# The seam between stages 3 and 4 of a four-stage transformer layer: a second row buffer, an earlier tile plan, pads on two queues, later waits

### What is the reference?

```python
x = x + xattn(_layernorm(x), ctx_512, ...)     # stage 1
x = x + attn(_layernorm(x), ...)               # stages 2 (scores) and 3 (values)
x = x + ffn(_layernorm(x), ...)                # stages 3 (routing, shared expert) and 4 (experts)

def ffn(x, rms_weight, router_w, w_gate, w_up, w_down, sw_gate, sw_up, sw_down):
    h = _rmsnorm(x, rms_weight)
    ht = h.reshape(-1, d)
    probs = jax.nn.softmax(ht @ router_w, axis=-1)
    topv, topi = jax.lax.top_k(probs, 2)
    topv = topv / jnp.sum(topv, axis=-1, keepdims=True)
    w_dense = jnp.zeros((t, 8)).at[jnp.arange(t)[:, None], topi].set(topv)
    g = jnp.einsum('td,edf->tef', ht, w_gate)
    u = jnp.einsum('td,edf->tef', ht, w_up)
    eo = jnp.einsum('tef,efd->ted', jax.nn.silu(g) * u, w_down)
    moe = jnp.einsum('te,ted->td', w_dense, eo)
    sh = jax.nn.silu(ht @ sw_gate) * (ht @ sw_up) @ sw_down
    return (moe + sh).reshape(b, s, d)
```

### What was edited?

- The last group's normalised rows go to `last_rows` instead of `h`. That is the room of the second kept buffer (`xb`), now wide enough for full rows. Its base sums are made in place in `x2`, with no copy, and its logits go to `nf`.
- ScalarE's normalising of the last group waits for the base store of the group before, not for that group's scatter; VectorE waits for that scatter before it writes the new slots.
- The tile plan is made by VectorE in stage 3's tail, ahead of the last four base sums, in kept buffers.
- The pads go out in two halves, four on SyncE's queue ahead of the last base stores, four on ScalarE's.
- Stage 3 no longer awaits the last scatters and base stores. Stage 4 awaits the scatters before its first row load, and the base stores before the first result and the first add.
- In stage 4 the `wd` of the first expert is loaded at once; the rest of the weights waits until the first four row tiles have landed.

```diff
+    def rows_of(g):
+        return last_rows if at_last(g) else h
+    def logits_of(g):
+        if at_last(g):
+            return nf[0:E, :, :].rearrange("p b k -> p (b k)")
+        return x2[0:E, TG - 1, :]
+    def base_of(g):
+        return x2 if at_last(g) else xb
...
+    def pad_rows(engine, e):
+        end = engine.value_load(ends_i[0:1, e:e + 1], min_val=e * REGION, max_val=e * REGION + T)
+        engine.dma_start(hx_dram[bass.ds(end, P), :], d["empty"]).then_inc(kept_sem["pad_rows"], 16)
...
 # SyncE, stage 3
             body(G - 1, True, False)
+            sp.wait_ge(s["wx_out"], NT * 32)
+            sp.wait_ge(s["ends"], 1)
+            for e in range(E // 2):
+                pad_rows(sp, e)
             last_base_store()
-            sp.wait_ge(s["wx_out"], NT * 32)
-            sp.wait_ge(s["base_out"], (G + TG) * 16)
...
 # GpSimd, stage 3
-            with pool.Fori(1, G) as g:
+            with pool.Fori(1, G - 1) as g:
                 for t in range(TG):
                     expert_split(g, t)
                 scatter(g - 1)
                 copy(g)
+            for t in range(TG):
+                expert_split(G - 1, t)
+            scatter(G - 2)
             scatter(G - 1)
-            pool.wait_ge(s["scattered"], G * TG * TOPK * 16)
...
 # ScalarE, stage 3
                 if first(g):
                     act.wait_ge(s["w_lo"], W_PARTS)
+                elif at_last(g):
+                    act.wait_ge(s["base_out"], G * 16)
                 else:
                     act.wait_ge(s["scattered"], g * TG * TOPK * 16)
                 act.wait_ge(s["hT_mm"], g * TG + TG)
                 for t in range(TG):
-                    nc.scalar.activation(h[:, t, 0:H], x2[:, t, :], ACT.Identity, bias=nbias[:, t:t + 1],
+                    nc.scalar.activation(rows_of(g)[:, t, 0:H], x2[:, t, :], ACT.Identity, bias=nbias[:, t:t + 1],
                                          scale=rstd[:, t:t + 1]).then_inc(s["hn"], 1)
...
             act.wait_ge(s["ends"], 1)
-            for e in range(E):
-                end = act.value_load(ends_i[0:1, e:e + 1], min_val=e * REGION, max_val=e * REGION + T)
-                act.dma_start(hx_dram[bass.ds(end, P), :], d["empty"]).then_inc(kept_sem["pad_rows"], 16)
+            for e in range(E // 2, E):
+                pad_rows(act, e)
...
 # VectorE, stage 3
+                if at_last(g):
+                    dve.wait_ge(s["scattered"], g * TG * TOPK * 16)
                 nc.vector.tensor_copy(slot_i[:, :, :], top).then_inc(s["routed"], 1)
...
             gated_low(G - 1, 0)
             gated_low(G - 1, 1)
+            dve.wait_ge(s["x2"], NT)
+            expert_plan()
             for t in range(TG):
                 base(G - 1, t)
...
 # SyncE, stage 4
-            for e in range(SOON):
+            down_weights(0)
+
+            sp.wait_ge(s[f"loaded{UE - 1}"], 16)
+            for e in range(1, SOON):
                 down_weights(e)
             expert_loads(SOON)
...
 # GpSimd, stage 4
             pool.wait_ge(s["pad_rows"], PADS * 16)
-            pool.wait_ge(s["tables"], 1)
+            pool.wait_ge(s["base_rows"], TG * 16)
...
 # ScalarE, stage 4
+                if isinstance(n, int) and n == 0:
+                    act.wait_ge(s["base_rows"], TG * 16)
...
             act.wait_ge(s["pad_rows"], PADS * 16)
-            act.wait_ge(s["tables"], 1)
+            act.wait_ge(s["last_rows"], TG * TOPK * 16)
             for i in range(UE):
                 load(0, i)
...
 # VectorE, stage 4: the plan's 26 lines are gone from here; TensorE no longer waits for them
```

More of the change, by code:

```diff
@@ L1383, with latent_values @@
 ROUTE_STEPS = 19
-def latent_values(nc, sb, pb, sem, d, x1_dram, probs_dram, nkv_dram, hx_dram, wx_dram, base_dram, out_pads, slab, tables, slot_i, filled, kept_sem, front, carried):
+def latent_values(nc, sb, pb, sem, d, x1_dram, probs_dram, nkv_dram, hx_dram, wx_dram, base_dram, out_pads, slab, tables, slot_i, filled, plan, last_rows, kept_sem, front, carried):
     x1_v, base_v = (a.rearrange("(g t p) d -> g p t d", t=TG, p=P) for a in (x1_dram, base_dram))
@@ L1398, in latent_values @@
     ident, before = square[:, 0:P], square[:, P:2 * P]
-    ones = sb("lv_ones", [P, P], F32)
+    ones = sb("lv_ones", [P, 1], F32)
     token_of, order, region = (table[:, a - C_TOKEN:z - C_TOKEN] for a, z in ((C_TOKEN, C_FIRST), (C_FIRST, C_SLOT), (C_SLOT, C_ADDS)))
@@ L1424, in latent_values @@
     xres = sb("lv_xres", [P, 2, H], F32)
-    x2 = sb("lv_x2", [P, TG, H], F32)
     h, xb = front
@@ L1430, in latent_values, with room_for @@
     aT = [sb(f"lv_aT{i}", [P, FC, GW], F32R) for i in range(2)]
-    lgT = x2[0:E, TG - 1, :]
+    def rows_of(g):
[6 more added lines that the diff above has]
+        return x2 if at_last(g) else xb
+    scratch = xres[:, :, :].rearrange("p a d -> p (a d)")
+    def room_for(start, *shape):
+        part = scratch[:, start:start + int(np.prod(shape))]
+        return part if len(shape) == 1 else part.rearrange("p (a b) -> p a b", a=shape[0])
+    passed = room_for(0, NTE, E)
+    expert_f, place, alike, whole = (room_for(NTE * (E + i), NTE) for i in range(4))
+    per, jump, per_i, *sums = (room_for(NTE * (E + 4) + i * E, E) for i in range(5))
+    per_i = per_i.bitcast(I32)
+    adds_full, number = (table[:, a - C_TOKEN:z - C_TOKEN] for a, z in ((C_ADDS, C_TILE), (C_TILE, C_END)))
     def small_bank(g):
@@ L1445, in latent_values @@
     hot = sb("lv_hot", [P, TOPK, TG, E], F32)
-    chosen = sb("lv_chosen", [P, TG, E], F32)
+    chosen = placed[:, 0]
     row = sb("lv_row", [P, 5, TG], F32)
@@ L1451, in latent_values @@
     mv = sb("lv_mv", [P, TG, 2], F32)
+    x2 = sb("lv_x2", [P, TG, H], F32)
     top = mv[:, :, :].rearrange("p t a -> p (t a)").rearrange("p (k t) -> p k t", k=TOPK)
@@ L1466, in latent_values @@
         wvo_mm wvo_hi wvo_lo w_hi w_lo n_hi n_lo pv_mm o_hi o_lo out_mm x2 moments copied stats hn hT_mm hT_hi
-        hT_lo lg_mm lg_sb lgT_mm logits route lead_in lead_out chosen rank_mm routed scattered ones settled_sp
+        hT_lo lg_mm lg_sb lgT_mm logits route lead_in lead_out chosen rank_mm routed scattered ones settled_sp plan_step
         wx_in0 wx_in1 wx_hi wx_lo wx_out ends gu_mm silu gated a_hi a_lo down_mm base ln_step settled settled_pe
@@ L1573, in last_base_store @@
                     sp.wait_ge(s["base"], G * TG + t + 1)
-                    sp.dma_start(base_v[G - 1][:, t, :], xb[:, t, :]).then_inc(s["base_out"], 16)
+                    sp.dma_start(base_v[G - 1][:, t, :], x2[:, t, :]).then_inc(kept_sem["base_rows"], 16)
             def body(g, back, ahead):
@@ L1638, in scatter @@
                         nc.gpsimd.indirect_dma_start(
-                            hx_dram, bass.IndirectOffsetOnAxis(ap=slot_i[:, k, t:t + 1], axis=0), h[:, t, :], None
-                        ).then_inc(s["scattered"], 16)
+                            hx_dram, bass.IndirectOffsetOnAxis(ap=slot_i[:, k, t:t + 1], axis=0), rows_of(g)[:, t, :], None
+                        ).then_inc(kept_sem["last_rows"] if at_last(g) else s["scattered"], 16)
             pool.wait_ge(s["w_lo"], W_PARTS)
@@ L1705, in logit_copy @@
                 act.wait_ge(s["lg_mm"], g + 1)
-                act.wait_ge(s["copied"], (g + 2) * TG)
-                nc.scalar.copy(lgT, lg_ps[0:E, :]).then_inc(s["lg_sb"], 1)
+                if at_last(g):
+                    act.wait_ge(s["n_lo"], NT)
+                else:
+                    act.wait_ge(s["copied"], (g + 2) * TG)
+                nc.scalar.copy(logits_of(g), lg_ps[0:E, :]).then_inc(s["lg_sb"], 1)
             def silu(g, m):
@@ L1716, in leads @@
                 act.wait_ge(s["lead_in"], g + 1)
-                nc.scalar.activation(h[:, :, HX_LEAD], lead, ACT.Tanh, scale=0.5).then_inc(s["lead_out"], 1)
+                nc.scalar.activation(rows_of(g)[:, :, HX_LEAD], lead, ACT.Tanh, scale=0.5).then_inc(s["lead_out"], 1)
             def gated_high(g, m):
@@ L1891, in first_choice @@
                 dve.wait_ge(s["logits"], g + 2)
-                if not first(g):
+                if not first(g) and not at_last(g):
                     dve.wait_ge(s["scattered"], g * TG * TOPK * 16)
-                pick(step, 0, lg, h[:, :, HX_FIRST])
+                pick(step, 0, lg, rows_of(g)[:, :, HX_FIRST])
                 step(nc.vector.scalar_tensor_tensor(masked, hot[:, 0], MASKED, lg, ALU.mult, ALU.add))
@@ L1912, in slots @@
                 dve.wait_ge(s["lead_out"], g + 1)
-                nc.vector.tensor_scalar(h[:, :, HX_SECOND_SHARE], h[:, :, HX_LEAD], -0.5, 0.5, ALU.mult, ALU.add)
+                nc.vector.tensor_scalar(rows_of(g)[:, :, HX_SECOND_SHARE], rows_of(g)[:, :, HX_LEAD], -0.5, 0.5, ALU.mult, ALU.add)
                 tokens = token_of[:, g * TG:(g + 1) * TG] if isinstance(g, int) else token_of[:, bass.ds(g * TG, TG)]
-                nc.vector.tensor_scalar(h[:, :, HX_TOKEN].bitcast(U32), tokens, -1.0, None, ALU.add)
```

(67 more changed lines are left out.)

### Where does the old version spend its time?

The page is one execution under the profiler, slowest core; times in us unless marked ns, Lnnn a source line. Parts: engine busy times, 40 slices in busy tenths (PEclk is TensorE's granted clock), DMA queues, the critical chain, the costliest instruction groups (busy, mean ns, idle before and its releaser), DMA issues. The chain is left out here.

```text
span 1886.7 us, 31862 instructions
## 1 busy us (share of the span) xinstructions
PE 1721.0 (91%) x9762; PEld 1307.7 (69%) x9763; DVE 981.6 (52%) x2291; ACT 752.8 (40%) x1405; POOL 599.5 (32%) x505
## 2 busy tenths in 40 slices
PE   6999998699999999948999999999985399999996
PEld 4777775577777777716887787787774266666664
DVE  5776775557777777664454454453442233333332
ACT  4676675445455555433323323323211023333332
POOL 6334431024333343422232432432422022332222
PEclk9999999799999999978999999999997699999999
DMA  5242332423333333366554555554624875555654
GB/s 193 97 137 94 117 112 83 147 73 94 91 91 93 100 117 95 100 197 176 137 177 135 161 167 137 175 153 141 197 85 168 344 190 102 100 100 100 102 101 60
DMA packets 131469, 246.98 MB, mean 131 GB/s; under 512 B 14032, under 2 KB 33360, under 8 KB 129360
## 3 DMA queue, kind: packets, MB, share of 16 engines
q1 hardware_dynamic: 105312, 185.82, 32.2%
q0 software_dynamic: 15344, 35.53, 10.2%
q10 hardware_dynamic: 10768, 25.07, 4.4%
HBM read 141.64 MB, written 90.59 MB: 123 GB/s over the span
## 5 line engine op out<-in xcount | busy, mean ns | idle before, releaser
L1818 DVE TENSOR_TENSOR slab<-lv_pv,slab 128x512 fp32r<-128x512 f32 x128 | 88.1, 690 | 245.4 <-ACT slab L1683 243.7
L1683 ACT CAST slab<-lv_pv 128x512 fp32r<-128x512 f32 x128 | 74.9, 587 | 342.1 <-PE lv_pv L2022 342.1
L2263 POOL DMA_INDIRECT out<-ex_y,ex_row_id x71 | 110.2, 1552 | 307.7 <-ACT ex_y L2302 160.7
L128 PE MATMUL lv_out<-slab 128*128 128x512 f32 x512 | 202.1, 395 | 0.0
L129 PE MATMUL lv_out<-slab 128*128 128x512 f32 x512 | 201.2, 393 | 0.0
L130 PE MATMUL lv_out<-slab 128*128 128x512 f32 x512 | 200.8, 392 | 0.0
L1613 POOL TENSOR_SCALAR lv_wx_low<-lv_wx_low,lv_rms_w 128x512 f32<-128x512 f32 x32 | 50.1, 1566 | 297.6 <-DMA wx<-lv_wx_low 247.9
L2436 PE MATMUL ex_y_ps<-ex_wd,ex_aT 128*128 x284 | 135.4, 600 | 2.5 <-DVE ex_aT L2386 1.9
L2378 DVE TENSOR_TENSOR ex_gated<-ex_gu_ps,ex_gated 128x256 f32<-128x256 f32 x71 | 30.1, 424 | 196.7 <-ACT ex_gated L2294 196.7
L2302 ACT ACTIVATE ex_y<-ex_y_ps,ex_share 128x512 f32<-128x512 f32 x71 | 48.9, 688 | 195.3 <-issue 187.3
L128 PE MATMUL ex_gu_ps<-slab,ex_hT 128*128 x284 | 118.9, 419 | 3.8 <-DVE ex_hT L2373 2.9
(11 more groups left out here) (313 smaller groups left out, 4325.4 us busy)
## 6 DMA issues: line engine op xcount, KB each, us to landing
lv_probs<-probs SPq DMA_DIRECT2D x96, 256.0 KB, 4.7
front<-hx ACTq DMA_DIRECT2D x71, 258.0 KB, 3.3
ls_qr<-ls_turned SPq DMA_DIRECT2D x128, 128.0 KB, 2.4
probs<-ls_parts SPq DMA_DIRECT2D x64, 256.0 KB, 2.3
slab<-wx SPq DMA_DIRECT2D x6, 2048.0 KB, 19.8
front<-in_xT SPq DMA_DIRECT2D x8, 1024.0 KB, 5.5
front<-in_x SPq DMA_DIRECT2D x8, 1024.0 KB, 6.4
xa_xres<-in_x SPq DMA_DIRECT2D x8, 1024.0 KB
```

The lines of the kernel that those rows point to most:

```text
L128: nc.tensor.matmul(out, a[0], b[0], start=first, stop=False)
L1683: nc.scalar.copy(oT[0][:, t % 2, :, b * S:(b + 1) * S], pv_ps[b % 2][:, :].rearrange("p (h q) -> p h q", h=NH)).then_inc(s["o_hi"], 1)
L1818: nc.vector.tensor_tensor(oT[1][part], pv_ps[b % 2][:, :].rearrange("p (h q) -> p h q", h=NH), oT[0][part].bitcast(F32), ALU.subtract).the ...
L2263: nc.gpsimd.indirect_dma_start(out_dram, bass.IndirectOffsetOnAxis(ap=row_id[:, i:i + 1], axis=0), y[:, i % 2, :], None, compute_op=ALU.ad ...
```

### How long did it take before?

| | before |
|---|---|
| median of 3 runs | 1892.25 us (1889.8 to 1892.91) |
| profiled execution, device time | 1888.39 us |
| its span | 1886.7 us |
| PE busy | 1721.0 us (91%) |
| DVE busy | 981.6 us (52%) |
| ACT busy | 752.8 us (40%) |
| POOL busy | 599.5 us (32%) |
| PE busy in 1410 to 1428 us | 0.00 us, DMA share 0.96 |
| PE busy in 1461 to 1491 us | 0.00 us |

### What was expected?

The prediction took a chain of waits between stages 3 and 4 as the bound, with steady tiles behind it. First transpose some 32 us earlier, third add 25: 1892 - 25 = 1867 us; it predicted 1868, range 1858 to 1879.

### What happened to the run time?

Change in run time: -0.97%.

The changed kernel took 1873.91 us (median of 4 runs, 1870.78 to 1877.23); the kernel before, on the same chip, took 1892.58 us (median of 4, 1889.8 to 1893.94). The ratio is 0.9903 with a 95% interval of 0.9884 to 0.9921: 18.7 us faster, give or take 3.5.

A forecast was written before the change was run, and what follows sets the result against it.

The forecast's parts named there:

- "About 14 us" from the normalising: End of stage 3: with a second buffer, the last group's normalising starts about 14 us earlier, as does everything up to routing.
- "Some 6 us" from the close of stage 3: Split pads, earlier plan and unawaited landings bring some 6 us beyond the 14; stage 4 opens at 1455 us, not 1474.7.
- The head of stage 4: Opening to first row load falls from 6.9 us to almost nothing, the load to 4 to 5; first transpose some 32 earlier.
- what is given back: First serial adds of stage 4, beside the weight stream: from about 1476 us, ending near 1508, 25 us earlier, not 32.
- the seam: The stretch from stage 3 to stage 4, 1410 to 1535 us of the span; later tiles keep a steady pace.
- The strongest way to the other side: Early stage 4: held-back weights and first adds lose more than 32 us, ending near 1900; slower by over 0.2%: 0.02.

### Why was the prediction right, and where it was off?

**The main cause.** The kernel became 18.7 us faster mainly because the last group's normalised rows got a buffer of their own. Before, ScalarE could not overwrite `h` until the previous group's scatter out of it had landed, and started 14.1 us after its scales were ready, with TensorE idle; now it starts 0.3 us after. Times "after the scales" are counted from the instruction that finishes the last group's scales, because single executions come to that point up to 9 us apart. With only the old wait put back the kernel took 1886.12 us where the changed one takes 1873.91, and its end came 15.2 us later after the scales. With the buffer alone, all else as before, the trace's end came 12.8 us earlier, of 20.6 us for the whole change. The medians give this kernel less: 1885.01 us, 8.9 us (5.7 to 11.9) faster than the kernel before. So the buffer carries about half of the gain by the medians and nearly two thirds by the traces.

**"About 14 us" from the normalising: right.** It came 13.9 us earlier after the scales. With the wait put back the end came 15.2 us later, so nothing behind it takes that back.

**"Some 6 us" from the close of stage 3: nearly.** Stage 4 opened 18.6 us earlier after the scales, so 4.7 us beyond the 13.9. I had put the plan ahead of the last base sums, and it turned out free there: with the plan back in stage 4 the stage opened no sooner.

**The head of stage 4, "some 32 us" earlier in all: right.** The first row load went out 0.8 us after the opening instead of 7.0 and landed in 3.7 us instead of 9.9 (I had expected 4 to 5), and the first transpose came 31.1 us earlier after the scales (46.4 against 77.5).

**What I had not counted.** The signal that expert 0's weights are ready stands on SyncE behind the new hold for the fourth row load. TensorE, in the timeline of the kernel before and then of the changed one:

```profile
1491.70 1.09 PE L2415 MATMUL ex_hT_ps<-square,front 128*128 128x128 f32 x4 [31.58 <-DMA front<-hx]
1494.38 0.79 PE L128 MATMUL ex_gu_ps<-slab,ex_hT 128*128 x1 [1.60 <-DVE ex_hT L2373]
```

```profile
1470.08 1.12 PE L2449 MATMUL ex_hT_ps<-square,front 128*128 128x128 f32 x4 [17.27 <-DMA front<-hx]
1474.27 0.79 PE L128 MATMUL ex_gu_ps<-slab,ex_hT 128*128 x1 [3.07 <-SPq L2305]
```

The matmul waits for SyncE's queue, 4.19 us behind the transposes, where it was 2.68 us before. Of the 31.1 us, 29.6 were left.

**The term that was mis-sized: what is given back, and when the adds begin.** I let the first add start 16 us behind the first transposes and the third end 25 us earlier, as a give-back of 7 us. The three adds took 11.74, 10.98 and 8.12 us, 32.5 us with the gaps where I had allowed 32: their length was right. Their start was not. The first add started 20.0 us behind the first transposes, and the third ended 19.8 us earlier after the scales. Of the 4.0 us, 1.6 stood in the kernel before already, where it was 17.6 us. The wait above adds 1.5 us. The remaining 0.8 us I put to the clock, since twelve expert matmuls of the first tile ran at the lower clock where nine did before; no run separates this. The delay of the early tiles (the time from the first to the last of the 71 silu of stage 4, beyond 70 steady steps of 5.18 us) rose by 8.5 us, from 5.8 to 14.3. TensorE's granted clock in the changed kernel, by the windows view (stretch, length, busy us of PE, PEld, DVE, ACT and POOL with the number of instructions, granted clock, DMA share, GB/s):

```profile
1460.00:1470.00 10.00, 0.00 (x0) 0.00 (x0) 0.00 (x0) 0.00 (x0) 0.00 (x0) 0.50 0.52 174
1470.00:1480.00 10.00, 6.85 (x19) 5.19 (x20) 1.04 (x4) 0.80 (x2) 0.00 (x0) 0.50 0.83 306
1480.00:1490.00 10.00, 8.84 (x40) 6.28 (x39) 3.69 (x12) 2.41 (x5) 0.00 (x0) 1.00 1.01 424
1490.00:1500.00 10.00, 10.00 (x44) 6.98 (x43) 3.00 (x8) 2.62 (x5) 1.62 (x1) 1.00 1.03 385
```

After its idle stretch the engine runs at 0.50 (1.2 GHz) through the whole first tile, whose expert matmuls follow at 0.43 us instead of 0.23, and at full clock (2.4 GHz) in the windows from 1480 us on. The DMA engines are full (shares of 1.01 and 1.03) just when the adds begin. That this is what makes them long was shown by loading the weights of experts 2 to 7 one expert at a time: the first three adds, with no stream beside them, were issued 5.8 and 5.7 us apart, and the first that met a weight load took 11.73 us.

The Trainium skill, "DMA: Bandwidth & Descriptors", section "Queues, rings and completion order", says that each DMA engine takes packets in turn from the queues that have work for it. The traces agree as far as they go: an add of about 5 us took 8.1 to 11.9 us while SyncE's queue was streaming, about twice as long. They don't show single packets of the two queues in turn.

**The total.** The terms came to 25 us and 1867 us, and 1873.91 us was measured, 7 us more. The trace shows 20.6 us in the seam and the medians 18.7 us, inside the stated range of 1858 to 1879. The 1.9 us between the two is less than the spread of the stages before the seam.

**The strongest way to the other side** was that the held-back stream would eat more than was won. It did cost adds, but no more than it saved: with the stream started at once the kernel took 1873.72 us, the first expert matmul came 4.4 us later, the delay of the early tiles was 4.2 us less, and the end fell 0.4 us from that of the changed kernel. The parts do not add up. Put back one at a time, the old wait, the plan, and landings with pads cost 15.2, 7.2 and 7.3 us, 29.7 in sum, where the whole change brought 20.6. One reason shows in the traces. Where the weight stream starts with stage 4, the delay of the early tiles grows as the stage's head gets shorter: 5.8 us in the kernel before (19.7 us from the opening to the first expert matmul), 8.5 with the buffer alone (18.2), 10.1 with all of the change but the hold (11.5). With the stream held back it is 14.2 to 16.3 us, whether the head takes 8.6 or 15.0 us. How plan, landings and pads share what they brought together stays open; each of these figures rests on one trace.

### What carries over to other kernels?

Where the last turn of a loop waits for a buffer that a slow scatter still reads, a second buffer for that turn alone takes the wait away; here the wait was 14 us. Look for it in the idle time of the engine that writes the buffer, and for old room that is free by then. Small serial work such as a plan can go into the tail of the stage before, beside work that ends later anyway. When a stage is made to start sooner, ask what its head shares with a bulk stream: here, holding the stream back only moved the collision, and cutting it into pieces made more of them.

### What was unexpected of the hardware?

- The same code ahead of the seam took up to 9.1 us longer in one execution than in another: in the seven traces of changed kernels its last matmul started at 1409.9 to 1419.0 us of some 1875 us. Gains of this size have to be counted from a point close to the change, or with many runs.
- A weight load of 2 MB with 0.5 MB beside it delayed the tiles by about 3.4 us wherever it fell in the steady state of stage 4, although TensorE needed nothing that it brought until several tiles later, and the DMA engines were busy for only 0.57 of the steady stretch (1560 to 1840 us) of the changed kernel.
- Between the last issue of stage 3 and the first of stage 4 lay 8.8 us, with the landings no longer awaited. In the other seven traces it was 8.3 to 10.6 us, and 8.3, 9.0 and 9.5 us in the three of them in which stage 3 awaits the landings. Which part of it is the clearing of semaphores, and which the barrier, wasn't measured.
